# ScalarE takes both second-layer relus of the first three tiles, and TensorE's order of groups, third layers and the third tile's first layer is changed

### What does this kernel compute?

```python
e = jnp.stack([tbl_0[ids[:, 0]], ..., tbl_25[ids[:, 25]]], axis=1)      # 512 x 26 x 128
combined = jnp.concatenate([dense_features[:, None, :], e], axis=1)     # 512 x 27 x 128
interactions = jnp.einsum('bnd,bmd->bnm', combined, combined)
interactions_flat = interactions[:, _TRIU_I, _TRIU_J]                   # 351 pairs
z = jnp.concatenate([dense_features, interactions_flat], axis=1)
h = jnp.concatenate([z, r_dense_features], axis=1)                      # 512 x 607
h = jnp.maximum(h @ W_top1 + b_top1, 0.0)                               # 512
h = jnp.maximum(h @ W_top2 + b_top2, 0.0)                               # 256
y = h @ W_top3                                                          # 1
```

### Which lines change?

Both second-layer relus of tiles 0 to 2 are made by ScalarE (tile 2's were so already; tile 3 keeps one on each engine). In the order of steps, the third layer of tile 0 stands behind all of tile 2's groups; that of tile 1 and `zt` of tile 2 stand behind only one of tile 3's groups; all of tile 2's first layer stands ahead of the last three groups of tile 3, with 3 warming matmuls in place of 6; both halves of tile 2's second layer stand between tile 3's second and third gram parts. In tile 0, a dense part and a group move one gram part ahead. Of tile 3's groups VectorE copies 1, 3 and 5 in place of 2, 4 and 5.

```diff
-WARM_3, WARM_4 = 4, 2
+WARM_4 = 3
@@ steps
-    order += gram(0, dense(0, 0), groups(1, 2), dense(0, 1) + groups(1, 3), groups(1, 4, 5) + groups(2, 0, 1)) + [("zt", 0, 0)]
+    order += gram(0, dense(0, 0), groups(1, 2) + dense(0, 1) + groups(1, 3), [], groups(1, 4, 5) + groups(2, 0, 1))
+    order += [("zt", 0, 0)]
     order += gram(1, layer1(0, 0, 1), layer1(0, 2, 3), groups(2, 2) + layer2(0, 0), layer2(0, 1) + dense(1, 0, 1))
-    order += groups(2, 3) + [("layer3", 0, 0)] + groups(2, 4, 5) + [("zt", 1, 0)]
+    order += groups(2, 3, 4, 5) + [("layer3", 0, 0), ("zt", 1, 0)]
     order += gram(2, layer1(1, 0, 1), layer1(1, 2, 3), layer2(1, 0), layer2(1, 1) + dense(2, 0, 1))
-    order += [("layer3", 1, 0)] + groups(3, 0, 1) + [("zt", 2, 0)] + layer1(2, 0, 1) + groups(3, 2)
-    order += [("warm", 2, WARM_3)] + groups(3, 3) + [("warm", 2, WARM_4)] + groups(3, 4, 5)
-    order += gram(3, [], layer1(2, 2, 3) + layer2(2, 0), [], layer2(2, 1) + dense(3, 0, 1) + [("layer3", 2, 0)])
+    order += groups(3, 0) + [("layer3", 1, 0), ("zt", 2, 0)] + groups(3, 1) + layer1(2, 0, 1) + groups(3, 2)
+    order += layer1(2, 2, 3) + groups(3, 3) + [("warm", 2, WARM_4)] + groups(3, 4, 5)
+    order += gram(3, [], layer2(2, 0, 1), [], dense(3, 0, 1) + [("layer3", 2, 0)])
@@ build
-    BESIDE_LAST_Z = TILES - 2
@@
-    BY_V += [("group", t, g) for t, g in ((0, 4), (0, 5), (1, 0), (1, 2), (1, 3), (2, 2), (3, 2), (3, 4), (3, 5))]
+    BY_V += [("group", t, g) for t, g in ((0, 4), (0, 5), (1, 0), (1, 2), (1, 3), (2, 2), (3, 1), (3, 3), (3, 5))]
@@ vector, layer2_relu
-                if t == BESIDE_LAST_Z:
+                if t < TILES - 1:
                     return
```

### Where does the old version spend its time?

How to read it: one execution, slowest core, us unless ns; L and a number is a source line. 1 busy time by engine, 2 the same in 40 slices (tenths; PEclk the granted TensorE clock), 3 DMA queues, 4 the chain that set the end, 5 groups by cost and what they waited for, 6 DMA issues and landing times.

```text
span 110.8 us, 3394 instructions
## 1 busy us (share of the span) xinstructions
PE 97.8 (88%) x1493; PEld 78.3 (71%) x1493; DVE 63.8 (58%) x101; ACT 53.9 (49%) x83; POOL 68.3 (62%) x75
## 2 busy tenths in 40 slices
PE   4949999999999998999965889968998678998993
PEld 4725676686866886886854679947987477896880
DVE  5498999999999999674027320560207206018130
ACT  4199969899999999044202602034021331023022
POOL 2777777777777777777777677777777760000000
PEclk9999999999999999999999999999999999999999
DMA  2999999989999122111221212222121111000000
GB/s 54 289 256 245 256 253 209 223 191 271 287 219 250 56 59 50 47 47 47 55 73 50 53 47 68 61 49 53 47 73 52 47 53 24 6 6 0 0 6 1
DMA packets 5877, 11.45 MB, mean 103 GB/s; under 512 B 1973, under 2 KB 3005, under 8 KB 5862
## 3 DMA queue, kind: packets, MB, share of 16 engines
q1 hardware_dynamic: 3668, 6.75, 24.7%
q0 software_dynamic: 2176, 4.46, 16.3%
q10 hardware_dynamic: 18, 0.02, 0.0%
HBM read 11.23 MB, written 0.00 MB: 101 GB/s over the span
## 4 chain that ended last, share of the span: by engine, by line
PE 74%; DVE 11%; ACT 8%; issue 4%; POOL 1%; POOLq 0%; ACTq 0%
PE mm_ps L382 31%; PE gram_ps L419 11%; DVE zf L595 10%; PE mm_ps L453 8%; PE l_ps L479 4%; PE tr_ps L403 4%; PE mm_ps L463 3%; ACT apart L649 2%; PE mm_ps L342 2%; PE l_ps L369 2%; PE gram_ps L369 2%; PE tr_ps L431 2%; ACT part_ring L654 2%; ACT x_all L276 1%; PE l_ps L487 1%
## 5 line engine op out<-in xcount | busy, mean ns | idle before, releaser
L332 POOL DMA_INDIRECT emb<-in_tbl,idx x68 | 67.4, 992 | 22.1 <-issue 20.1
L382 PE MATMUL mm_ps<-hot_ring,part_ring 125*128 125x512 f32 x144 | 39.6, 428 | 1.4 <-ACT part_ring L654 1.4
L382 PEld LDWEIGHTS mm_ps<-hot_ring,part_ring 125*128 125x128 f32 x144 | 28.5, 205 | 9.6 <-ACT part_ring L654 2.2
L541 DVE TENSOR_TENSOR hot_ring<-gram_ps,row 125x1536 fp32r<-125x1536 f32 x10 | 17.4, 1753 | 2.0 <-PE gram_ps L369 1.6
L595 DVE STREAM_TRANSPOSE zf<-gram_ps 128x96 f32<-128x96 f32 x36 | 10.2, 284 | 12.3 <-PE gram_ps L419 11.1
L419 PE MATMUL gram_ps<-x_all 128*32 128x27 f32 x1024 | 13.2, 195 | 1.8 <-issue 1.1
L661 ACT COPY x_all<-mm_ps 128x512 f32<-128x512 f32 x9 | 10.9, 1213 | 7.4 <-PE mm_ps L382 7.2
L419 PEld LDWEIGHTS gram_ps<-x_all 128*32 128x32 f32 x1024 | 11.2, 109 | 4.4 <-issue 2.9
L276 ACT COPY x_all<-tr_ps 128x512 f32<-128x512 f32 (+2 forms) x15 | 8.4, 585 | 11.7 <-PE tr_ps L403 11.5
L541 DVE TENSOR_TENSOR hot_ring<-l_ps,row 125x1536 fp32r<-125x1536 f32 x8 | 14.0, 1753 | 0.0
L403 PE MATMUL tr_ps<-ident,emb 128*128 128x128 f32 x68 | 11.1, 278 | 1.6 <-ACT x_all L276 1.2
(11 more groups left out here) (44 smaller groups left out, 63.5 us busy)
## 6 DMA issues: line engine op xcount, KB each, us to landing
table_ring<-in_tbl SPq DMA_DIRECT2D x9, 448.0 KB
emb<-in_tbl,idx POOLq DMA_INDIRECT x68, 3.2
w1z<-in_W_pairs SPq DMA_DIRECT2D x1, 756.0 KB
w<-in_W_top SPq DMA_DIRECT2D x1, 512.0 KB, 12.2
table_ring<-in_tbl SPq DMA_DIRECT2D x9, 52.0 KB
dense_sb<-in_r_dense_features SPq DMA_DIRECT2D x1, 256.0 KB, 6.6
w1a<-in_W_top SPq DMA_DIRECT2D x1, 256.0 KB, 4.7
w1d<-in_W_top SPq DMA_DIRECT2D x1, 256.0 KB, 5.7
```

Source lines behind the costliest of these rows:

```text
L332: nc.gpsimd.indirect_dma_start(out=emb[:, t % 2, COL[f], :], out_offset=None, in_=tables[f], in_offset=bass.IndirectOffsetOnAxis(ap=idx[:, ...
L382: last = nc.tensor.matmul(mm_ps[o % 2][:, 0:B], part(o, k)[:, c * D:(c + 1) * D], hot(o, c, c + 1), start=(c == 0 and k == 0), stop=(c == ...
L541: nc.vector.tensor_tensor(hot(o, lo, hi), want(o)[0:RP, :].unsqueeze(1).to_broadcast(shape), row[0:RP, k, lo:hi].unsqueeze(2).to_broadcast ...
```

### What were the times without the change?

| | before |
|---|---|
| median of 3 runs | 112.84 us |
| lowest, highest | 111.91, 114.44 us |
| profiled execution, its own time | 112.68 us |
| its span | 110.8 us |
| PE busy | 97.8 us (88%) |
| PEld busy | 78.3 us (71%) |
| DVE busy | 63.8 us (58%) |
| ACT busy | 53.9 us (49%) |
| POOL busy | 68.3 us (62%) |

### What was expected?

The bound was taken as one chain through TensorE and VectorE's transposes of the pair products, with the gathers a near second limit ahead of the last tile; 1.1 + 0.64 = 1.75 us, 112.84 to 111.1 us, range 109.9 to 112.3.

### What happened to the run time?

| | before | after |
|---|---|---|
| median of 20 runs | 112.71 us | 111.77 us |
| lowest, highest | 111.91, 114.55 us | 111.33, 113.58 us |
| profiled execution, its own time | 112.68 us | 111.37 us |
| its span | 110.8 us | 109.6 us |
| granted TensorE clock, mean | 1.000 | 0.984 |

What follows compares the result with a forecast made beforehand.

Steps and rivals of the forecast that it cites:

- its two terms, 1.10 and 0.64: 1.1 us saved up to tile 3's first pair product, and 0.64 us saved inside tile 3's pair products.
- the term inside tile 3's pair products: Inside tile 3's pair products: 1.53 us of first layer goes out, 0.89 us of second layer comes in, 0.64 us saved.
- The first tile's reordering I take as nothing: In tile 0: the changed order of steps was taken to have no effect on the time.
- The savings behind tiles 1 and 2: Ahead of the transposes of the rows: 0.6 to 0.7 us saved at tile 1, some 1.9 us at tile 2.
- The gathers as a floor: Ahead of tile 3: the last gather lands at about 92.5 us, so only 1.1 us of 2.5 us comes through.

### Why the prediction missed

The forecast was 1.75 us, 112.84 to 111.1 us (its two terms, 1.10 and 0.64, make 1.74). Measured were 112.71 to 111.77 us, ratio 0.9937 (0.9916 to 0.9958), 0.94 us by the medians and 1.2 us by the two profiled spans. The direction was right, the range held the time, and the size was not.

- **The main cause, and the step that failed: the term inside tile 3's pair products.** A tile's pair products are four parts of 64 fast matmul passes, and layers of the tile before stand between them. The prediction took the first layer's 1.53 us out of this stretch, put 0.89 us of the second layer in, and wrote 0.64 us saved. Measured from the first pair product to VectorE's block transposes the stretch went from 4.97 to 5.25 us: 0.28 lost. That is 0.92 us off, more than the whole distance between 1.75 and the spans' 1.23. Three amounts make it up: a gap of 0.52 us 45 passes into the last two gram parts; the second layer, which took 1.98 us whole and not 2 x 0.89; and about 0.2 us more for the last two parts, whose cause is open (they took 1.43 us where no gap stood, and 1.24 before). The gap is the supply of instructions: TensorE's come in blocks of 256, and in this execution a block was usable 2.8 us after the middle of the one ahead was passed. With 1.53 us of long matmuls gone from between the fast gram parts, TensorE ran ahead of it. With 166 unneeded waits added far ahead, the gap moved from pass 45 to pass 90, where the grid of 256 then falls; with half of the second layer taken out of the stretch, 0.89 us and 16 instructions, it moved by 8 passes and grew to 1.07 us, and the stretch became only 0.34 us shorter. The size of the gap changes between executions: in seven profiled executions of kernels with this order of the last tile it was 0 to 0.52 us, and the whole stretch took 4.72 to 5.25 us. The 4.33 us that the forecast needed came in none; without a gap 0.25 us were saved, not 0.64.
- **"The first tile's reordering I take as nothing": tile 1 came 1.15 us later.** It puts tile 0's last two gram parts back to back. They ended 0.60 us earlier, TensorE then stood for 2.13 us on its instructions, and the granted clock fell from 1.00 to 0.50 (2.4 to 1.2 GHz) for 3.4 us, so that tile 1's block transposes began 1.15 us later than before. The kernel before idles at the same place for 1.2 to 1.4 us and keeps its clock. The Trainium skill, "TensorE: Matmul & The Clock Gate", section "What's actually happening", sets that clock by how busy TensorE has recently been; the clock that fell behind the longer gap agrees. Alone on the kernel before, this edit made it slower: ratio 1.004 (1.0006 to 1.0075), some 0.45 us, with the mean clock at 0.97 to 0.985 in all ten runs and 1.00 in all 26 of the kernel before beside it.
- **The savings behind tiles 1 and 2 were larger than forecast.** ScalarE's relus and the later third layers did what was said: from the block transposes of a tile to the next transposes of its rows it took 3.40 us in place of 4.48 at tile 1 (forecast 0.6 to 0.7 saved, came 1.08, and 0.78 with tile 0's order put back) and 2.97 in place of 5.05 at tile 2 (forecast 1.9, came 2.08).
- **The gathers as a floor: right for some executions, not all.** The prediction let only 1.1 us through, with tile 3's first pair product at 93.35 us. It began at 92.94, which the gathers allowed since the last one began at 88.80 and not 90.00. That was luck: their row was 1.13 us ahead at 46 us, before anything that the change touches. It gave back 0.41 us of the 0.92 missed above. With tile 0's order put back, tile 1 was 1.04 us earlier, the last gather began at 90.01 and landed at 92.57, TensorE waited 0.81 us for it, and the product began at 93.49: the forecast mechanism with its size, and 111.97 us in place of 111.77. So undoing the costly edit brought nothing there. With four of the last tile's gathers left out as well, the stretch with that wait became 0.91 us shorter. On another chip the change gave 1.79 us with all gathers and 1.51 with four left out: no sign of a loss to them, though the two numbers are too uncertain to exclude one.
- **What stays open.** The same kernels gave 0.9937 in the 20 runs and 0.9834 (0.9775 to 0.9893) on that other chip, where in the profiled execution the gap inside tile 3's pair products was 0.03 us and the last gather began at 89.22. How much of the missing 0.8 us of the medians is the instruction gap and how much the gathers, in executions that were not profiled, was not separated. In the profiled pair the gathers took nothing. The profiled execution of the kernel after (111.37 us) was also one of its fastest, 0.40 us under the median. Part of that is the clock: its mean was 0.984, as in eleven of the 20 runs (0.984 or 0.985, median 111.67 us), but seven had 0.968 or 0.969, about twice the time at half clock (median 111.90). Where the second loss stands, no trace shows.

### What carries over to other kernels?

On an engine that runs hundreds of tiny instructions in a row, count instructions as well as time: here a block of 256 took 3.93 us (56.59 to 60.52) though TensorE worked for 1.8 of it, and long matmuls between them were cover and not only cost. When work is moved away from such a run, look where the 256-grid falls before crediting the saving, and read the gap in more than one execution. A saving ahead of a stream with a fixed pace, as 68 gathers of 1.25 us each, is worth at most what that stream leaves, and the pace has to be read in more than one execution: the last gather began anywhere from 88.8 to 90.5 us.

### What did the runs show of the hardware?

- One instruction packet took from 0.88 to 1.54 us to arrive in the profiled executions, with no pattern that I could find; the gap at one and the same place in one and the same kernel was 0.52 us in one execution and 0.03 in another.
- Where TensorE stood idle for a block, its first instruction ran 1.25 to 1.5 us after the packet had arrived (59.11 to 60.52, 95.72 to 97.23, and 95.29 to 96.64 us with half of the second layer moved).
- The lookups have two starts: the third table's first matmul began near 15.6 to 16.1 us in some executions and near 18 in others, and all behind it moved by 1.6 to 2.1 us.
